# Second attention: probabilities placed in 4 KB runs, side work in another order, query and key parts made whole and placed by DMA

## The diff under test

Probabilities: the transposed tile is laid out with the band of 32 keys outermost, so that each partition's data of one placing DMA is one run of 4 KB, in the source and in the destination (before, 512-byte runs). The transpose reads its input in another block order, and the product with the values reads the placed tile in four runs of 128 elements.

Queries and keys: ScalarE and VectorE make the high and the low part of a 512-column piece each in one operation on 128 partitions, into two small tiles used in turn, and DMAs place them: 8 for a key piece, 4 for a query piece. Before, each part was made in two 64-partition operations, in place, and only keys were copied (8 DMAs a step). The key pieces now come first.

Order: the addition of the output projection comes one unit earlier relative to the projection after it, the second block's dividing, mixing and adding one unit later, the spread of the first block's inverse sums three units earlier, and the second query piece moves behind the first piece of values.

```diff
@@ class FullPlan
-    PIECE_AT = [2, 4, 6, 10, 12, 14]
-    VALUES_AT = [[], [], [], [0, 1], [2], [3, 4], [5], [6, 7]]
-    MIX_AT, SPREAD_AT = 1, 0
+    PIECE_AT = [2, 4, 6, 11, 9, 14]
+    VALUES_AT = [[], [], [], [0, 1], [2], [3, 4], [5], [6, 7], [], [], [], [0], [1, 2], [3, 4], [5], [6, 7]]
+    def values_at(self, u):
+        n = u // self.PER_BLOCK - 1
+        return n, self.VALUES_AT[u % self.PER_STEP] if 0 <= n < self.BLOCKS else []
+    def block_at(self, u, first, second):
+        n = u // self.PER_BLOCK - 2
+        return n if 0 <= n < self.BLOCKS and u % self.PER_STEP in (first, second) else None
+    def divide_at(self, u):
+        return self.block_at(u, 0, 9)
+    def mix_at(self, u):
+        return self.block_at(u, 1, 10)
+    def add_at(self, u):
+        return self.block_at(u, 1, 10)
+    def spread_at(self, u):
+        n, i = divmod(u, self.PER_BLOCK)
+        if u % self.PER_STEP == 8 and 0 <= n - 2 < self.BLOCKS - 1:
+            return n - 2
+        if u % self.PER_STEP == 13 and n - 1 < self.BLOCKS or n == self.BLOCKS and i == 5:
+            return n - 1
+        return None
@@ tiles and helpers
-    COPIES = QB * L1_PER * 2 * 16
+    KEY, QUERY = 8 * 16, 4 * 16
+        part_hi, part_lo = sb("part_hi", [P, 2, HALF], F32R), sb("part_lo", [P, 2, HALF], F32R)
-        turned = sb("turned", [P, plan.TURNED, KT, 4, TPB, 32])
-        probsT = sb("probsT", [P, plan.RING, KT, HALF])
+        turned = sb("turned", [P, plan.TURNED, 4, KT, TPB, 32])
+        probsT = sb("probsT", [P, plan.RING, 4, KT, P])
         def piece(n):
-            return slice(n // 2 * HALF, (n // 2 + 1) * HALF), n % 2
+            return slice(n % 2 * HALF, (n % 2 + 1) * HALF), n < 2
+        def placed(s, n):
+            return s * (KEY + QUERY) + KEY + QUERY * (n // QB)
@@ SyncE
-            def copy_keys(s, half):
-                columns = slice(half * HALF, (half + 1) * HALF)
-                sp.wait_ge(qk_taken, plan.QK * s + 2 * half + 2)
+            def place_part(s, n):
+                columns, is_key = piece(n)
+                b = s % BATCH
+                sp.wait_ge(qk_taken, plan.QK * s + n + 1)
                 for h, rows in enumerate(HALVES):
-                    for part in (k_hi, k_lo):
-                        sp.dma_start(part[HALVES[1 - h], s % BATCH, h, columns].bitcast(F32),
-                                     part[rows, s % BATCH, h, columns].bitcast(F32)).then_inc(keys_in, 16)
+                    if is_key:
+                        for to in HALVES:
+                            sp.dma_start(k_hi[to, b, h, columns].bitcast(F32),
+                                         part_hi[rows, n % 2, :].bitcast(F32)).then_inc(part_placed[n % 2], 16)
+                            sp.dma_start(k_lo[to, b, h, columns].bitcast(F32),
+                                         part_lo[rows, n % 2, :].bitcast(F32)).then_inc(part_placed[n % 2], 16)
+                    else:
+                        sp.dma_start(q[rows, b, h, columns].bitcast(F32),
+                                     part_hi[rows, n % 2, :].bitcast(F32)).then_inc(part_placed[n % 2], 16)
+                        sp.dma_start(q[HALVES[1 - h], b, h, columns].bitcast(F32),
+                                     part_lo[rows, n % 2, :].bitcast(F32)).then_inc(
+                            part_placed[n % 2], 16)
             def place_quad(m):
...
-                        sp.dma_start(probsT[to_band, m % plan.RING, :, a * P:(a + 1) * P],
-                                     turned[from_band, m % plan.TURNED, :, c].rearrange("p k t i -> p k (t i)")
-                                     ).then_inc(quad_in[m % plan.RING], 16)
+                        sp.dma_start(probsT[to_band, m % plan.RING, a].rearrange("p k i -> p (k i)"),
+                                     turned[from_band, m % plan.TURNED, c].rearrange("p k t i -> p (k t i)")).then_inc(quad_in[m % plan.RING], 16)
-                if (made := plan.piece_at(u)) is not None and made[1] in (1, 3):
-                    copy_keys(made[0], made[1] // 2)
+                if (made := plan.piece_at(u)) is not None and made[1] < plan.QK:
+                    place_part(*made)
@@ TensorE
             def score(u):
                 if u % plan.PER_STEP == 0:
-                    pe.wait_ge(qk_taken, plan.QK * (s + 1))
-                    pe.wait_ge(keys_in, COPIES * (s + 1))
+                    pe.wait_ge(part_placed[0], placed(s, 2))
+                    pe.wait_ge(part_placed[1], placed(s, 1))
+                if u % plan.PER_STEP == plan.PER_BLOCK:
+                    pe.wait_ge(part_placed[1], placed(s, 3))
             def values(n, k):
-                                            probsT[:, (L1_PER * n + h) % plan.RING, k, :], start=k == 0, stop=k == KT - 1)
+                                            probsT[:, (L1_PER * n + h) % plan.RING, :, k, :], start=k == 0, stop=k == KT - 1)
-                if i == plan.SPREAD_AT and n >= 2:
-                    spread(n - 2)
-                if i == plan.MIX_AT and n >= 2:
-                    mix(n - 2)
+                if (n := plan.spread_at(u)) is not None:
+                    spread(n)
+                if (n := plan.mix_at(u)) is not None:
+                    mix(n)
@@ VectorE
             def turn(u):
-                nc.vector.transpose(turned[:, m % plan.TURNED, :, :, t, :].rearrange("p k c i -> p (k c) i"),
-                                    probs[:, u % plan.PROBS, :].rearrange("p (b i) -> p b i", i=32)).then_inc(turned_ready, 1)
+                nc.vector.transpose(turned[:, m % plan.TURNED, :, :, t, :],
+                                    probs[:, u % plan.PROBS, :].rearrange("p (k c i) -> p c k i", c=4, i=32)).then_inc(turned_ready, 1)
             def low(s, n, bank):
-                dve.wait_ge(qk_hi, L1_PER * (plan.QK * s + n + 1))
-                for h, rows in enumerate(HALVES):
-                    if is_key:
-                        last = nc.vector.tensor_tensor(k_lo[rows, b, h, columns], bank[rows, :],
-                                                       k_hi[rows, b, h, columns].bitcast(F32), ALU.subtract)
-                    else:
-                        last = nc.vector.scalar_tensor_tensor(q[HALVES[1 - h], b, h, columns], bank[rows, :], L1_SCALE,
-                                                              q[rows, b, h, columns].bitcast(F32), ALU.mult, ALU.subtract)
-                last.then_inc(qk_taken, 1)
+                dve.wait_ge(qk_hi, plan.QK * s + n + 1)
+                out, high = part_lo[:, n % 2, :], part_hi[:, n % 2, :].bitcast(F32)
+                if piece(n)[1]:
+                    nc.vector.tensor_tensor(out, bank, high, ALU.subtract).then_inc(qk_taken, 1)
+                else:
+                    nc.vector.scalar_tensor_tensor(out, bank, L1_SCALE, high, ALU.mult, ALU.subtract).then_inc(qk_taken, 1)
-                if i == 0 and n >= 2:
-                    divide(n - 2)
-                if i == 2 and n >= 2:
-                    add_mix(n - 2)
+                if (n := plan.divide_at(u)) is not None:
+                    divide(n)
+                if (n := plan.add_at(u)) is not None:
+                    add_mix(n)
@@ ScalarE
             def high(s, n, bank):
                 act.wait_ge(qk_products, plan.QK * s + n + 1)
-                for h, rows in enumerate(HALVES):
-                    nc.scalar.activation((k_hi if is_key else q)[rows, s % BATCH, h, columns], bank[rows, :], ACT.Copy,
-                                         scale=1.0 if is_key else L1_SCALE).then_inc(qk_hi, 1)
+                if n >= 2:
+                    act.wait_ge(part_placed[n % 2], placed(s, n - 2))
+                elif s:
+                    act.wait_ge(part_placed[n % 2], placed(s - 1, n + 2))
+                nc.scalar.activation(part_hi[:, n % 2, :], bank, ACT.Copy,
+                                     scale=1.0 if piece(n)[1] else L1_SCALE).then_inc(qk_hi, 1)
...
-                if i == plan.SPREAD_AT and n >= 2:
-                    take_spread(n - 2)
+                if (n := plan.spread_at(u)) is not None:
+                    take_spread(n)
```

More of the change, by code:

```diff
@@ L678 @@
     BLOCKS = UNITS // PER_BLOCK
+    END = UNITS + 2 * PER_BLOCK
     SLOTS, PROBS, TURNED, RING = 3, 2, 2, 3
     PIECES, QK = 6, 4
-    PIECE_AT = [2, 4, 6, 10, 12, 14]
-    VALUES_AT = [[], [], [], [0, 1], [2], [3, 4], [5], [6, 7]]
-    MIX_AT, SPREAD_AT = 1, 0
+    PIECE_AT = [2, 4, 6, 11, 9, 14]
+    VALUES_AT = [[], [], [], [0, 1], [2], [3, 4], [5], [6, 7], [], [], [], [0], [1, 2], [3, 4], [5], [6, 7]]
     LOAD_AT, SPLIT_AT = 7, 8
@@ L732, in full_attention @@
         qk_products, qk_hi, qk_taken = sem("qk_products"), sem("qk_hi"), sem("qk_taken")
-        v_products, v_taken, keys_in = sem("v_products"), sem("v_taken"), sem("keys_in")
+        v_products, v_taken = sem("v_products"), sem("v_taken")
+        part_placed = [sem("part_placed0"), sem("part_placed1")]
```

(59 more changed lines are left out.)

## The program it belongs to

```python
def _L1_attn_ref(hidden_states, Wq, Wkv, Wo, bo):
    scale = DIM_HEAD ** (-0.5)                      # DIM_HEAD = 64, HEADS = 16
    q = hidden_states @ Wq
    kv = hidden_states @ Wkv
    k, v = jnp.split(kv, 2, axis=-1)
    q, k, v = (_heads_to_batch(t, HEADS) for t in (q, k, v))
    scores = jnp.einsum('bid,bjd->bij', q, k) * scale
    probs = jax.nn.softmax(scores, axis=2)
    out = jnp.einsum('bij,bjd->bid', probs, v)
    return _batch_to_heads(out, HEADS) @ Wo + bo

x = x + _L0_attn_ref(_layernorm(x), ...)
x = x + _L0_ffn_ref(_layernorm(x), ...)
x = x + _L1_attn_ref(_layernorm(x), ...)            # the part that changes
x = x + _L1_ffn_ref(_layernorm(x), ...)             # 64 experts
```

## The kernel as it stood

| | |
|---|---|
| time, median of 3 (lowest, highest) | 1621.57 us (1619.51, 1627.65) |
| profiled execution: its own time | 1627.01 us |
| profiled execution: span | 1625.3 us |
| mean granted TensorE clock | 0.908 |
| busy, share of the span: PE, DVE, ACT | 83%, 80%, 50% |
| data moved by DMA | 216.53 MB, 311465 packets |
| packets under 2 KB | 294080 |

### One profiled run, no edit

The page is one execution under the profiler, slowest core; times in us unless marked ns, Lnnn a source line. Parts: engine busy times, 40 slices in busy tenths (PEclk is TensorE's granted clock), DMA queues, the critical chain, the costliest instruction groups (busy, mean ns, idle before and its releaser), DMA issues. The chain is left out here.

```text
span 1625.3 us, 20086 instructions
## 1 busy us (share of the span) xinstructions
PE 1350.3 (83%) x6408; PEld 794.8 (49%) x6408; DVE 1301.4 (80%) x2123; ACT 807.5 (50%) x1324; POOL 142.3 (9%) x157
## 2 busy tenths in 40 slices
PE   6999999875688878787878787878878549999998
PEld 3444444444344434443444344444434237888886
DVE  6788888536887887888878888887887477999998
ACT  2166566633544444554445445554444225666665
POOL 3311222111000000000000000000000001111110
PEclk9899999867798999998989899998989768999999
DMA  5600010001767777877777777777677607666663
GB/s 186 205 28 27 27 53 2 2 1 26 176 158 176 165 165 179 182 168 169 179 162 177 172 181 171 172 181 176 156 161 166 149 15 167 155 154 154 154 154 78
DMA packets 311465, 216.53 MB, mean 133 GB/s; under 512 B 22080, under 2 KB 294080, under 8 KB 307200
## 3 DMA queue, kind: packets, MB, share of 16 engines
q1 hardware_dynamic: 311216, 215.18, 56.8%
q10 hardware_dynamic: 144, 0.07, 0.0%
HBM read 54.07 MB, written 9.96 MB: 39 GB/s over the span
## 5 line engine op out<-in xcount | busy, mean ns | idle before, releaser
L983 ACT ACTIVATE a_probs<-a_scores,a_neg_max 128x1024 f32<-128x1024 f32 x256 | 285.4, 1115 | 241.8 <-DVE a_neg_max L891 240.1
L891 DVE TENSOR_REDUCE a_neg_max<-a_scores 128x1 f32<-128x1024 f32 x256 | 309.9, 1211 | 96.3 <-PE a_scores L821 94.4
L900 DVE STREAM_TRANSPOSE a_turned<-a_probs 128x1024 f32<-128x1024 f32 x256 | 316.2, 1235 | 28.2 <-DMA a_probsT<-a_turned 22.4
L832 PE MATMUL a_out_ps<-a_probsT,a_v 128*64 128x512 f32 x1024 | 279.2, 660 | 54.1 <-issue 53.8
L820 PE MATMUL a_scores<-a_k_hi,a_q 128*128 128x512 f32 x512 | 236.8, 463 | 10.5 <-ACT a_probs L983 5.9
L821 PE MATMUL a_scores<-a_k_lo,a_q 128*128 128x512 f32 x512 | 217.5, 425 | 0.0
L579 ACT ACTIVATE a_probsT<-a_slots 128x1024 f32<-128x1024 f32 (+1 forms) x192 | 153.4, 811 | 113.7 <-PE a_slots L401 112.2
L820 PEld LDWEIGHTS a_scores<-a_k_hi,a_q 128*128 128x128 f32 x512 | 105.6, 206 | 117.5 <-issue 62.2
L832 PEld LDWEIGHTS a_out_ps<-a_probsT,a_v 128*64 128x64 f32 x1024 | 67.2, 146 | 186.4 <-issue 186.4
L1274 ACT ACTIVATE silu<-gate 128x512 f32<-128x512 f32 x132 | 79.0, 599 | 100.6 <-PE gate L1230 100.6
L821 PEld LDWEIGHTS a_scores<-a_k_lo,a_q 128*128 128x128 f32 x512 | 107.1, 209 | 17.6
(11 more groups left out here) (191 smaller groups left out, 2141.9 us busy)
## 6 DMA issues: line engine op xcount, KB each, us to landing
a_probsT<-a_turned SPq DMA_DIRECT2D x1024, 128.0 KB, 2.4
moe_comb<-comb_dram SPq DMA_DIRECT2D x64, 512.0 KB, 6.4
a_k_hi<-a_k_hi SPq DMA_DIRECT2D x64, 128.0 KB, 2.3
a_k_lo<-a_k_lo SPq DMA_DIRECT2D x64, 128.0 KB, 2.3
moe_w<-moe_w_dram SPq DMA_DIRECT2D x33, 192.0 KB, 4.7
a_q<-stacks_dram SPq DMA_DIRECT2D x32, 128.0 KB, 2.7
a_k<-stacks_dram SPq DMA_DIRECT2D x8, 512.0 KB, 4.4
stacks_dram<-a_probsT SPq DMA_DIRECT2D x6, 512.0 KB, 5.2
```

What stands on the lines that cost most here:

```text
L832: last = nc.tensor.matmul(out_ps[rows, :], v[:, s % BATCH, k, rows], probsT[:, (L1_PER * n + h) % plan.RING, k, :], start=k == 0, stop=k = ...
L891: nc.vector.tensor_reduce(neg_max[:, i:i + 1], scores[:, u % plan.SLOTS, :], axis=AX.X, op=ALU.max, negate=True).then_inc(max_ready, 1)
L900: nc.vector.transpose(turned[:, m % plan.TURNED, :, :, t, :].rearrange("p k c i -> p (k c) i"), probs[:, u % plan.PROBS, :].rearrange("p ( ...
L983: nc.scalar.activation(probs[:, u % plan.PROBS, :], scores[:, u % plan.SLOTS, :], ACT.Exp, bias=neg_max[:, j:j + 1], accum_out=sums[:, n % ...
```

## Measured

Run time went up by 9.9%.

The changed kernel took 1783.04 us (median of 4 runs, 1776.12 to 1787.74) against 1624.21 us of the kernel before in the same comparison: a ratio of 1.0985, with a 95% interval of 1.0942 to 1.1028. It is 159 us slower.

What follows compares the result with a forecast made beforehand. No engine was full; TensorE and VectorE waited for each other, with TensorE's floor some 47 us a step. From 1621.6 us, minus 83 over 16 steps, plus 5 of prologue, it predicted 1543 us, 8 in 10 between 1508 and 1582.

Steps and rivals of the forecast that it cites:

- 83 us less in the attention's 16 steps: Second attention: each of 16 steps 5.2 us shorter, 50.3 us instead of 55.5, 83 us in all.
- 5 us more in its prologue: Prologue of the second attention: some 5 us of placing latency added, once.
- the way to slower that came true: SyncE's queue: longer runs don't shorten the issue, 61 us of queue per step exceeds 55.5, about 1710 us; slower 0.08.
- 61 us of queue a step: SyncE's queue in the slower case: 88 DMAs a step at 0.69 us each.
- the price of a placing DMA: SyncE's queue: 0.43 us for each of 64 DMAs with 4 KB runs, from the first attention's 128 KB loads.
- room under a step of 50: SyncE's queue: 64 x 0.43 + 24 x 0.6 = 42 us a step, then 49, so it fits under 50.
- A 128-partition operation costs VectorE as much as a 64-partition one: Making the parts: four of eight VectorE half operations go, at 689 ns each, saving 2.8 us a step.
- TensorE's wait for the addition into x: Before the query and key projections: most of 79.5 us in 750, 5.9 us a step, should go.
- the savings: Per step: 2.8 us of VectorE operations, 5.9 of TensorE's wait, 1.6 of transposes waiting for DMA; overlapping, taken as 5.2.

## Looking back

### Why the prediction was wrong

**What was predicted.** The forecast was 1543 us, 83 us less in the attention's 16 steps and 5 us more in its prologue. It measured 1783 us. It named the way to slower that came true, the placing DMAs filling SyncE's queue, but gave slower only 0.08 and reckoned 1710 us for it. That it comes within 73 us is in part luck: its 61 us of queue a step took 0.69 us a DMA, where 0.63 to 0.64 was measured, and it had no term for SyncE's waits, 8.7 us a step, so the step is 56 us of work with waits on top and not 61 without.

**The step that failed: the price of a placing DMA.** The forecast took 0.43 us for each 128 KB DMA with 4 KB runs, from loads of the first attention that came four at a time into an idle queue, and so 42 us of queue per step, with room under a step of 50. In a steady stream the same bytes in 4 KB runs took 10.05 to 10.27 us for 16, thus 0.63 to 0.64 us each; 512-byte runs 0.66; copies of 64 partitions with 2 KB runs 0.64 from start to start. At these rates the 88 DMAs are 56 us. Among these copies between bands of 32 or 64 partitions a DMA's time in a busy queue is its bytes divided by 198 to 207 GB/s and hardly depends on its number of packets: eight times fewer packets in a group bought 5% of its time. The 0.43 us was the time to hand a DMA over, which shows only as long as the queue has room. The kernel before already had both signs of it. Its key copies have 2 KB runs and start 0.64 us apart when one follows another. And in the same place of the first attention a load of 512 KB was handed over in 0.42 us as well, and landed 4.4 us (median) after its issue:

```profile
39.99 0.42 SPq L320 DMA_DIRECT2D a_k<-stacks_dram  x1
```

```profile
a_k<-stacks_dram SPq DMA_DIRECT2D x8, 512.0 KB, 4.4
```

The trace agrees with a rule of the Trainium skill, page "SBUF — State Buffer", section "Door 1: The DMA port swizzle (why `[64,N]` ≈ `[32,N]`)": a transfer on partitions 0 to 31 or 0 to 63 reaches only 8 of 16 ports and tends to about 218 GB/s. Here 128 KB on 64 partitions every 0.64 us are 205 GB/s and on 32 partitions every 0.63 us 207 GB/s, both just under it. SyncE's queue itself can do more. In another stretch of the kernel before it has only stores to DRAM, of 96 and 128 partitions, and moves 374 GB/s (the last column):

```profile
44.00:54.00 10.00, 9.98 (x35) 3.90 (x34) 7.45 (x32) 0.59 (x2) 8.78 (x5) 1.00 1.02 374
```

**Main cause.** Making the parts on 128 partitions needs 24 placing DMAs a step for 8, 3 MB for 1 MB, and they share a queue that was nearly full. With 64 DMAs of probabilities the queue has 56 us of work a step, where the kernel before had 47.4 us of it in a step of 55.5 us. With the parts made in place again and all else changed the kernel took 1634.9 us: 148 of the 159 us are the placing, its bytes and the waits that come with it. In the kernel before, 16 more DMAs of 128 KB a step, into a tile that nobody reads, made 1706.1 us from 1619.4: 87 us from bytes alone, although SyncE's waits fell from 6.2 to 0.7 us a step and so made up for part of them. In the changed kernel they grew to 8.7 us: of its 10.8 us more a step, some 8.6 are work of the queue and 2.5 are these waits. With the placing DMAs on GpSimd's queue the same bytes took 1675.4 us, 40 us above the kernel with the parts in place, while a DMA that places a key part took 4.4 us to land instead of 2.3. The Trainium skill, page "DMA: Bandwidth & Descriptors", section "Issuing engines are not separate DMA queues", says that transfers of all issuing engines run on the same 16 DMA engines. The trace agrees as far as it goes: with GpSimd issuing too, the DMAs of SyncE's own queue landed after 2.7 us for 2.4.

**The second part, waits in SyncE's stream.** The forecast had no term for them. SyncE issues in program order, and at unit 11 it waits for the second query piece before it may place the probabilities of units 8 to 11. The queue idled up to 6.8 us there, 80.9 us of 750. In the new order this piece depends on the queue itself. The kernel before has its last query or key piece at unit 10, ahead of the block's first product with the values. The changed kernel has it at unit 11, behind that product, which waits for the queue's last group (in one step the group ends at 903.75 us, the product starts at 905.59, the piece's projection at 907.50, and the queue goes on at 910.33). So a late group makes the piece late, and the late piece makes the next group late. In the kernel before the longest wait for a piece was 2.9 us. Placing the probabilities first gave back 38 us (1745.5 us); most of the wait then came at the next free buffer. A run with the piece ahead of the product was not made, so what TensorE's order costs here is read from the timeline and not measured.

**Steps that held, and what they were worth.** A 128-partition operation costs VectorE as much as a 64-partition one, as forecast (672 to 692 ns against 689), so four of eight went. What that saves without its DMAs was not measured. The new order took TensorE's wait for the addition into x from 79.5 to 1.0 us of 750, and that did not shorten the step. With the parts in place and the new order the time was 1634.9 us, and TensorE waited 135.6 us in front of the products with the values (31.5 before). The forecast had taken 5.2 us a step off for the savings, a choice below their sum of 10.3 that no row gives, as if nothing else stood behind them. Behind them stood the time from the last transpose of a group to its landing, 10.1 us of queue and some 2 us more, and the buffer that must be free before it starts (SyncE waited 126.3 us for it, 46.4 before). A fourth buffer brought 30 us (1605.3 us), 1.0% under the kernel before. The remaining 122.6 us of waiting there were not taken apart further, and the old order was not run with four buffers. Why the new order loses 23 us with three buffers is therefore shown only as far as these waits go.

**The longer runs** were worth 0.6% alone: with nothing else changed the kernel took 1612.05 us (ratio 0.9939), 10 us less. The queue itself had 0.03 us less to do for each of 64 DMAs a step, 31 us in all, so only a third of it reached the time.

**The clock** fell along with the busy share of TensorE, from 0.91 to 0.82 in the same 160 us stretch. Between 892 and 905 us TensorE was granted 0.50, its lower level of 1.2 GHz, after 7 us in which it was busy for 4.9, and in the last 9 us of this it idled; its 512-column products took 0.63 us. From 908.7 us on it was granted 1.00, 2.4 GHz, and they took 0.39 us. What the clock cost by itself was not measured.

### What to carry to other kernels

Before half of an engine's operations are traded for DMAs, take the queue's bytes per step at the spacing that a busy queue shows, not at the spacing of DMAs issued into an empty one, and compare it with the step: here 88 x 0.64 = 56 us against 55.5. Leave room for the waits in the stream that issues them, here 6.2 us a step already in the kernel before. A transfer between SBUF bands of 32 or 64 partitions moved 198 to 207 GB/s here, and longer runs hardly helped it. In a stream that issues DMAs for several purposes, a wait for one purpose delays all behind it; before such a wait, see whether what it waits for depends in turn on the DMAs just issued.

### What the runs showed of the hardware that was not expected

Between SBUF bands, 128 KB took 0.64 us of the queue on 64 partitions with 2 KB runs and 0.63 us on 32 partitions with 4 KB runs. With 512-byte runs, eight times as many packets, it was 0.66 us, so the packets changed a DMA's time by 5%. With two queues issuing, a stretch of 16 us between 540 and 1180 us moved up to 249 GB/s, where SyncE's queue alone came to at most 214 in such a stretch in any of the runs; the DMAs then took longer each (4.4 us from GpSimd's queue, for 2.3 us, to land).
